# A graph network on one core: the low part of the sixth chunk of G formed by GpSimd in place of VectorE

## The chip, the cores and the metric

The kernel runs on one core of a Trainium2 chip. The metric is device time in microseconds: the median of several executions. A core has TensorE (matmuls; PE in the profile, its weight loads PEld), VectorE (DVE), ScalarE (ACT), GpSimd (POOL) and SyncE (SP, which here only issues DMAs). Each engine runs its own instructions in order and waits on semaphores that other engines count up.

## The reference

The input x is normalised per row and passed through a ReLU, three layers of graph attention with a feed-forward part follow, and x is added at the end. 64 graphs of 128 nodes with 256 features; the hidden width is 1024. Cut to what matters:

```python
for l in range(attn_w.shape[0]):                       # 3 layers
    si = x @ attn_w[l, :d]
    sj = x @ attn_w[l, d:]
    scores = si[:, :, None] + sj[:, None, :] + attn_b[l]
    scores = jnp.where(scores >= 0, scores, 0.2 * scores)
    scores = jnp.where(mask, scores, -jnp.inf)
    attn = jax.nn.softmax(scores, axis=-1)
    agg = jnp.einsum('bij,bjd->bid', attn, x)
    h = layernorm(x + agg, g1[l], beta1[l])
    ff = jax.nn.gelu(h @ W1[l] + b1[l], approximate=False) @ W2[l] + b2[l]
    x = layernorm(h + ff, g2[l], beta2[l])
```

## The kernel before

Four graphs (512 tokens) make an item; there are 16 items in each of the 3 layers, 48 in all. The feed-forward products are made in two parts for precision: h, the weights and G (the gelu's output) are each split into a high part in fp32r and a low part, the difference. A product is then three matmuls: high by high, high by low, low by high.

The hidden width is worked through in 8 chunks of 128 (c = 0 to 7). For each chunk TensorE makes U = W1 h (line 984, six matmuls of 512 columns), ScalarE applies the gelu twice, to G (line 494) and, rounded, to Ghi (line 496), and then Glo = G - Ghi is formed: this is `split_g`, one tensor_tensor of 128 x 512. Two chunks later TensorE multiplies Ghi and Glo by W2 into F (line 1009, twelve matmuls). G has two buffers, so that gelu of chunk c waits until Glo of chunk c - 2 is formed (`wait_glo`); Ghi and Glo have four.

`POOL_CHUNKS = (0, 7)` names the chunks whose Glo GpSimd forms (line 369); VectorE forms the other six (line 699). Each of the two engines counts its own semaphore, `glo_pool` and `glo_ready`.

Between the chunks each engine does what belongs to the items around: the order is written out by hand in the `body` functions. VectorE, while item n is at chunk 4, finishes the second layer norm of the item before, `centre2` (line 738, reads F in PSUM) and `finish2` (line 746, four instructions that read xs and the row of beta2 in SBUF), and in layer 0 the mask of a new input group (line 613). At chunk 5 comes the masking of the scores (line 647), at chunk 6 the leaky ReLU (line 653) and the row maximum (line 659), which ScalarE's exponentials (line 427) wait for; then the residual (line 681) of the next item. GpSimd's order per item is Glo of chunk 0, the reciprocal roots of the layer norms (lines 344 to 357), Hlo of the next item (`split_h`, line 364, two instructions, when ScalarE has made Hhi behind chunk 3), and Glo of chunk 7. In layer 2 it also adds the input to a finished item (`output`, line 383), which SyncE stores; SyncE then loads the next xin, and at the very end VectorE adds a row to the last xin (line 907) before it finishes the last item.

In layer 0, items 0 to 11, each item also takes in a new group: statistics (line 597), normalisation on ScalarE (line 418) and the mask (line 613). At a change of layer VectorE also forms W1lo and W2lo (lines 753 and 759). A layer's middle items run in a loop of two items per pass, with the semaphore values in registers.

Of the kernel before, what the change touches and what calls it, by code (L numbers as in the profile page):

```python
# [17 lines left out]
EPS = 1e-5  # L18
SLOPE = 0.2
BIG = 3.0e38  # L20
POOL_CHUNKS = (0, 7)
LAG = 2
HEAD = 4

# [1 line left out]
def gnn_kernel(nc, x, adj, attn_w, attn_b, W1, b1, W2, b2, g1, beta1, g2, beta2, out):  # L26
# [23 lines left out]
    KH = HID // P  # L50
# [5 lines left out]
    with ExitStack() as ctx:  # L56
# [6 lines left out]
        def sem(name):  # L63
            return ctx.enter_context(nc.semaphore(name))
# [107 lines left out]
        glo_ready = sem("glo_ready")  # L172
        glo_pool = sem("glo_pool")
# [28 lines left out]
        def steps(engine, body):  # L202


            for l in range(L):
                head = 3 if l == 0 else 1
                tail = ITEMS - 5 if l == 0 else ITEMS - 3
                for i in range(head):
                    body(l, i, i % 2)
                with engine.Fori(0, (tail - head) // 2) as j:  # L210
                    body(l, 2 * j + head, 1)
                    body(l, 2 * j + head + 1, 0)
                for i in range(tail, ITEMS):
                    body(l, i, i % 2)

        def at(l, i, off):

            n = l * ITEMS + i + off
            if isinstance(n, int) and not 0 <= n < STEPS:
                return None  # L220
            return n

        def group(l, i, off):
            return (i + off) % ITEMS if isinstance(i, int) else i + off

        def layer(l, i, off):
            return (l * ITEMS + i + off) // ITEMS if isinstance(i, int) else l

        def input_group(l, i, off):

            return i + off if l == 0 and (not isinstance(i, int) or i + off < ITEMS) else None
# [9 lines left out]
        def after(engine, semaphore, value):  # L241

            if not isinstance(value, int) or value > 0:
                engine.wait_ge(semaphore, value)

        def wait_glo(engine, n, c):

            if c in POOL_CHUNKS:
                engine.wait_ge(glo_pool, 2 * n + POOL_CHUNKS.index(c) + 1)
            else:  # L250
                engine.wait_ge(glo_ready, (KH - 2) * n + c)

        block = ctx.enter_context(nc.Block())

# [74 lines left out]
        @block.gpsimd  # L329
        def _(pool):  # L330
            nc.gpsimd.memset(ident[:, :], 0.0).then_inc(s_id, 1)
            nc.gpsimd.memset(mhalf[:, :], -0.5).then_inc(s_id, 1)
            nc.gpsimd.memset(epsc[:, :], EPS).then_inc(s_id, 1)
            nc.gpsimd.memset(mone[:, :], -1.0).then_inc(s_id, 1)
            pool.wait_ge(s_id, 4)
            nc.gpsimd.affine_select(out=ident[:, :], in_=ident[:, :], compare_op=ALU.not_equal, fill=1.0,
                                    base=0, pattern=[[-1, P]], channel_multiplier=1).then_inc(s_id, 1)

            def rstd(n, mv, mv_done, ve, rs, steps_sem):

                pool.wait_ge(mv_done, GPI * (n + 1))
                if steps_sem is in_rs:
                    after(pool, x0_done, GPI * n)
                nc.gpsimd.tensor_tensor(ve[:, :], mv[:, :, 1], epsc[:, :], ALU.add).then_inc(steps_sem, 1)  # L344
                pool.wait_ge(steps_sem, 2 * n + 1)
                nc.gpsimd.tensor_tensor(rs[:, :], ve[:, :], mhalf[:, :], ALU.pow).then_inc(steps_sem, 1)  # L346

            def rstd1(n):

                pool.wait_ge(mv1_done, GPI * (n + 1))  # L350
                after(pool, n1_done, GPI * n)
                nc.gpsimd.tensor_tensor(ve1[:, :], mv1[:, :, 1], epsc[:, :], ALU.add).then_inc(rs1_steps, 1)
                nc.gpsimd.tensor_tensor(nm1[:, :], mv1[:, :, 0], mone[:, :], ALU.mult).then_inc(rs1_steps, 1)
                pool.wait_ge(rs1_steps, 4 * n + 2)
                nc.gpsimd.tensor_tensor(rs1[:, :], ve1[:, :], mhalf[:, :], ALU.pow).then_inc(rs1_steps, 1)
                pool.wait_ge(rs1_steps, 4 * n + 3)
                nc.gpsimd.tensor_tensor(nmr1[:, :], nm1[:, :], rs1[:, :], ALU.mult).then_inc(rs1_steps, 1)  # L357

            def split_h(n, p):

                after(pool, u_ready, KH * (n - 1))
                for k in range(KD):
                    pool.wait_ge(h_act, 2 * (KD * n + k) + 2)
                    nc.gpsimd.tensor_tensor(Hlo[p][:, k, :], hT[:, k, :], Hhi[p][:, k, :].bitcast(F32),  # L364
                                            ALU.subtract).then_inc(h_lo, 1)

            def split_g(n, c):
                pool.wait_ge(gelu_done, 2 * (KH * n + c) + 2)
                nc.gpsimd.tensor_tensor(Glo[c % 4][:, :], G[:, c % 2, :], Ghi[c % 4][:, :].bitcast(F32),  # L369
                                        ALU.subtract).then_inc(glo_pool, 1)  # L370

            rstd(0, mv0, in_mv, ve0, rs0, in_rs)
            rstd(1, mv0, in_mv, ve0, rs0, in_rs)
            rstd1(0)
            rstd(2, mv0, in_mv, ve0, rs0, in_rs)
            split_h(0, 0)
            rstd(3, mv0, in_mv, ve0, rs0, in_rs)

            def output(n, g):

                pool.wait_ge(x_done, GPI * (n + 1))
                pool.wait_ge(s_res, 16 * (g + 1))
                nc.gpsimd.tensor_tensor(xs[:, g, :, :], xs[:, g, :, :], xin[:, :, :], ALU.add).then_inc(o_ready, 1)

            def body(l, i, p):
                nxt, prev = at(l, i, 1), at(l, i, -1)
                split_g(at(l, i, 0), 0)
                if nxt is not None:
                    rstd1(nxt)
                if input_group(l, i, 4) is not None:  # L390
                    rstd(input_group(l, i, 4), mv0, in_mv, ve0, rs0, in_rs)
                if prev is not None:
                    rstd(prev, mv2, mv2_done, ve2, rs2, rs2_steps)
                if nxt is not None:
                    split_h(nxt, 1 - p)
                finished = prev is not None and layer(l, i, -1) == L - 1
                if finished and nxt is None:
                    output(prev, group(l, i, -1))
                split_g(at(l, i, 0), KH - 1)
                if finished and nxt is not None:  # L400
                    output(prev, group(l, i, -1))

            steps(pool, body)
            for b in range(BANKS):
                two = slice(b * PER, (b + 1) * PER)
                pool.wait_ge(mv2_done, GPI * (STEPS - 1) + (b + 1) * PER)
                nc.gpsimd.tensor_tensor(ve2[:, two], mv2[:, two, 1], epsc[:, two], ALU.add).then_inc(rs2_steps, 1)
                pool.wait_ge(rs2_steps, 2 * (STEPS - 1) + 2 * b + 1)
                nc.gpsimd.tensor_tensor(rs2[:, two], ve2[:, two], mhalf[:, two], ALU.pow).then_inc(rs2_steps, 1)
# [3 lines left out]
        def _(act):  # L413
# [72 lines left out]
            def gelu(n, l, c):  # L486

                m = KH * n + c
                act.wait_ge(u_ready, m + 1)
                if c >= 2:  # L490
                    wait_glo(act, n, c - 2)
                elif not isinstance(n, int) or n > 0:
                    wait_glo(act, n - 1, KH + c - 2)
                nc.scalar.activation(G[:, c % 2, :], U[:, c % 2, :], ACT.Gelu, bias=b1c[:, l, c:c + 1]).then_inc(gelu_done, 1)  # L494
                after(act, w2_done, m - 3)
                nc.scalar.activation(Ghi[c % 4][:, :], U[:, c % 2, :], ACT.Gelu, bias=b1c[:, l, c:c + 1]).then_inc(gelu_done, 1)  # L496
# [72 lines left out]
        def _(dve):  # L569
# [126 lines left out]
            def split_g(n, c):  # L696
                m = KH * n + c
                dve.wait_ge(gelu_done, 2 * m + 2)
                nc.vector.tensor_tensor(Glo[c % 4][:, :], G[:, c % 2, :], Ghi[c % 4][:, :].bitcast(F32),  # L699
                                        ALU.subtract).then_inc(glo_ready, 1)  # L700
# [115 lines left out]
            def body(l, i, p):  # L816
# [3 lines left out]
                for c in range(KH):  # L820
                    if c == 3 and prev is not None:
                        dve.wait_ge(bn2, GPI * (prev + 1))
                    if c == 2 and new is not None:
                        dve.wait_ge(in_bn, GPI * (new + 1))
                    if c not in POOL_CHUNKS:
                        split_g(n, c)
# [257 lines left out]
```

## Time and profile before

| what | us |
|---|---|
| median of 3 runs | 1278.56 (1278.07 to 1279.85) |
| the profiled execution | 1279.99 |
| its span | 1278.2 |
| TensorE busy | 1233.0 (96%) |
| VectorE busy | 1149.6 (90%) |
| ScalarE busy | 1064.3 (83%) |
| GpSimd busy | 578.1 (45%) |

A busy share is an average over the whole span. The first 76 us hold the start; layer 0 goes to about 458 us, layer 1 to 864 us, layer 2 to the end. The granted clock of TensorE is 0.995 of full speed over the span. Two Glo splits per item stand on GpSimd (96, mean 1405 ns) and six on VectorE (288, mean 694 ns).

### The profile page before, as it was taken

Reading aid. Unit: us, or ns where it says so; the run is one execution under the profiler, and the core shown is the slowest. Engines: PE = TensorE matmul, PEld = TensorE weight load, DVE = VectorE, ACT = ScalarE, POOL = GpSimd, SP = SyncE. Lnnn points to the kernel's source line nnn. Section 1 sums busy time; section 2 is a strip of 40 time slices with the busy share of each in tenths; the row PEclk is TensorE's granted clock in tenths of the full one; section 3 lists DMA queues with packets and bytes.
Section 4 is the critical chain, followed back from the end, with each engine's and each line's share of the span. In section 5 each row is a group of like instructions: output and inputs, shape, how many; then the busy total and the mean of one; then the engine's idle time right before and its main releaser. Section 6 shows DMA issues by size and latency. Waiting matters only on the chain.

```text
span 1278.2 us, 26875 instructions
## 1 busy us (share of the span) xinstructions
PE 1233.0 (96%) x7936; PEld 1114.4 (87%) x7936; DVE 1149.6 (90%) x2978; ACT 1064.3 (83%) x1945; POOL 578.1 (45%) x538
## 2 busy tenths in 40 slices
PE   4689999999999999999999999999999999999997
PEld 3578998888899989999999999998999999999996
DVE  7889999999999899989998999899989998998755
ACT  4899899889988888888888888888888888888852
POOL 1434445444534453445344434444555555454642
PEclk9999999999999999999999999999999999999999
DMA  7211111111200003000000000000111121111112
GB/s 206 67 42 59 35 33 41 58 33 33 91 9 10 9 18 121 9 8 16 8 8 9 16 8 9 17 10 9 43 47 44 43 72 49 41 58 57 42 34 83
DMA packets 58475, 51.32 MB, mean 40 GB/s; under 512 B 13616, under 2 KB 51376, under 8 KB 58416
## 3 DMA queue, kind: packets, MB, share of 16 engines
q1 hardware_dynamic: 44880, 38.17, 9.9%
q10 hardware_dynamic: 13536, 12.42, 3.4%
q8 instruction: 30, 0.49, 0.2%
q14 instruction: 29, 0.24, 0.1%
HBM read 42.09 MB, written 8.48 MB: 40 GB/s over the span
## 4 chain that ended last, share of the span: by engine, by line
PE 72%; issue 10%; DVE 8%; POOL 3%; ACT 3%; DMA 2%; SPq 1%; DVEq 1%; ACTq 0%; POOLq 0%
PE F L1009 32%; PE U L984 31%; PE T L959 5%; PE T L968 2%; PE T L952 1%; DVE junk L585 1%; DVE Glo L699 1%; DVE xs L746 1%; POOL Hlo L364 1%; DVE xs L738 1%; DVE st L688 1%; DMA ab<-in_L_gnn_attn_b_dram 1%; POOL Glo L369 1%; POOL rs L346 1%; SPq L282 1%
## 5 line engine op out<-in xcount | busy, mean ns | idle before, releaser
L1009 PE MATMUL F<-W2hi,Ghi 128*128 128x256 f32 x1536 | 443.1, 288 | 6.8 <-DVE Glo L699 3.0
L1009 PE MATMUL F<-W2lo,Ghi 128*128 128x256 f32 x1536 | 429.1, 279 | 0.0
L1009 PE MATMUL F<-W2hi,Glo 128*128 128x256 f32 x1536 | 428.7, 279 | 0.0
L494 ACT ACTIVATE G<-U,b1c 128x512 f32<-128x512 f32 x384 | 264.4, 689 | 154.7 <-PE U L984 150.6
L369 POOL TENSOR_TENSOR Glo<-G,Ghi 128x512 fp32r<-128x512 f32 x96 | 134.9, 1405 | 424.1 <-ACT Ghi L496 424.1
L1009 PEld LDWEIGHTS F<-W2hi,Ghi 128*128 128x128 f32 x1536 | 290.0, 189 | 23.0 <-issue 6.0
L1009 PEld LDWEIGHTS F<-W2lo,Ghi 128*128 128x128 f32 x1536 | 290.1, 189 | 13.1
L1009 PEld LDWEIGHTS F<-W2hi,Glo 128*128 128x128 f32 x1536 | 289.6, 189 | 0.0
L699 DVE TENSOR_TENSOR Glo<-G,Ghi 128x512 fp32r<-128x512 f32 x288 | 199.7, 694 | 91.6 <-ACT Ghi L496 91.4
L496 ACT ACTIVATE Ghi<-U,b1c 128x512 fp32r<-128x512 f32 x384 | 263.4, 686 | 0.0
L984 PE MATMUL U<-Hhi,W1hi 128*128 128x512 f32 x768 | 244.1, 399 | 5.7 <-ACT Ghi L496 3.1
L984 PE MATMUL U<-Hlo,W1hi 128*128 128x512 f32 x768 | 240.0, 394 | 0.0
L984 PE MATMUL U<-Hhi,W1lo 128*128 128x512 f32 x768 | 239.2, 393 | 0.0
L585 DVE SCALAR_TENSOR_TENSOR junk<-xs,rows 128x256 bf16<-128x256 f32 x384 | 187.9, 544 | 14.5 <-DVE st L688 11.7
L984 PEld LDWEIGHTS U<-Hlo,W1hi 128*128 128x128 f32 x768 | 144.4, 188 | 32.4 <-POOL Hlo L364 0.3
L984 PEld LDWEIGHTS U<-Hhi,W1lo 128*128 128x128 f32 x768 | 144.7, 188 | 31.7
L344 POOL TENSOR_TENSOR ve<-mv,epsc 128x4 f32<-128x4 f32 x63 | 54.4, 863 | 224.8 <-DVE mv L732 177.8
L364 POOL TENSOR_TENSOR Hlo<-hT,Hhi 128x512 fp32r<-128x512 f32 x96 | 139.9, 1476 | 6.9 <-ACT Hhi L469 6.8
L984 PEld LDWEIGHTS U<-Hhi,W1hi 128*128 128x128 f32 x768 | 117.3, 189 | 7.0 <-issue 6.9
L346 POOL TENSOR_TENSOR rs<-ve,mhalf 128x4 f32<-128x4 f32 x63 | 108.6, 1724 | 4.9
L427 ACT ACTIVATE e<-t,negm 128x128 f32<-128x128 f32 x192 | 98.5, 515 | 13.7 <-DVE negm L659 13.1
L459 ACT ACTIVATE r<-r,nmr,rs 128x256 f32<-128x256 f32 x188 | 97.5, 593 | 5.0 <-POOL nmr L357 4.9
(83 smaller groups left out, 1810.2 us busy)
## 6 DMA issues: line engine op xcount, KB each, us to landing
t<-sj_dram ACTq DMA_DIRECT2D x46, 256.0 KB, 3.1
xs<-in_x_dram SPq DMA_DIRECT2D x16, 512.0 KB, 4.0
xin<-in_x_dram SPq DMA_DIRECT2D x16, 512.0 KB, 3.8
out_dram<-xs SPq DMA_DIRECT2D x15, 512.0 KB, 4.6
adjin<-in_adj_dram SPq DMA_DIRECT2D x16, 256.0 KB, 2.8
W1raw<-in_L_gnn_W_dram SPq DMA_DIRECT2D x3, 1024.0 KB, 9.2
W2raw<-in_L_gnn_W_dram SPq DMA_DIRECT2D x3, 1024.0 KB, 7.7
rows<-in_L_gnn_attn_w_dram SPq DMA_DIRECT2D x3, 256.0 KB, 6.6
```

What stands on the lines that cost most here:

```text
L346: nc.gpsimd.tensor_tensor(rs[:, :], ve[:, :], mhalf[:, :], ALU.pow).then_inc(steps_sem, 1)
L364: nc.gpsimd.tensor_tensor(Hlo[p][:, k, :], hT[:, k, :], Hhi[p][:, k, :].bitcast(F32), ALU.subtract).then_inc(h_lo, 1)
L369: nc.gpsimd.tensor_tensor(Glo[c % 4][:, :], G[:, c % 2, :], Ghi[c % 4][:, :].bitcast(F32), ALU.subtract).then_inc(glo_pool, 1)
L427: nc.scalar.activation(e[:, q, :], t[:, :, q], ACT.Exp, bias=negm[:, q:q + 1], accum_out=den[:, q:q + 1]).then_inc(exp_done, 1)
L459: nc.scalar.activation(rt[:, q, :], rt[:, q, :], ACT.Identity, bias=nmr1[:, q:q + 1], scale=rs1[:, q:q + 1]).then_inc(n1_done, 1)
L494: nc.scalar.activation(G[:, c % 2, :], U[:, c % 2, :], ACT.Gelu, bias=b1c[:, l, c:c + 1]).then_inc(gelu_done, 1)
L496: nc.scalar.activation(Ghi[c % 4][:, :], U[:, c % 2, :], ACT.Gelu, bias=b1c[:, l, c:c + 1]).then_inc(gelu_done, 1)
L585: nc.vector.scalar_tensor_tensor(out=junk[:, k % 2, :], in0=xs[:, g, q, :], scalar=1.0, in1=row(l, a), op0=ALU.mult, op1=ALU.mult, accum_o ...
L699: nc.vector.tensor_tensor(Glo[c % 4][:, :], G[:, c % 2, :], Ghi[c % 4][:, :].bitcast(F32), ALU.subtract).then_inc(glo_ready, 1)
L959: last = nc.tensor.matmul(T[:, q // PER, (q % PER) * D:(q % PER + 1) * D], eT[:, q, :], xs[:, g, q, :], start=True, stop=True, skip_group_ ...
L984: last = nc.tensor.matmul(U[:, c % 2, :], w[:, k, cols], h[:, k, :], start=(at_ == 0), stop=(at_ == len(pairs) - 1))
L1009: last = nc.tensor.matmul(F[:, p, b, d0:d0 + D], g[:, toks], w[:, c, :], start=(c == 0 and q % PER == 0 and at_ == 0), stop=(c == KH - 1 a ...
```

## The change

Chunk 5 joins the chunks whose Glo GpSimd forms. VectorE's loop over the chunks leaves out every chunk in `POOL_CHUNKS`, so it has five splits per item. GpSimd's new one stands behind Hlo and ahead of chunk 7. The values that are waited for follow the new counts.

```diff
-POOL_CHUNKS = (0, 7)
+POOL_CHUNKS = (0, 5, 7)
...
             if c in POOL_CHUNKS:
-                engine.wait_ge(glo_pool, 2 * n + POOL_CHUNKS.index(c) + 1)
+                engine.wait_ge(glo_pool, len(POOL_CHUNKS) * n + POOL_CHUNKS.index(c) + 1)
             else:
-                engine.wait_ge(glo_ready, (KH - 2) * n + c)
+                before_c = sum(1 for at_ in range(c + 1) if at_ not in POOL_CHUNKS)
+                engine.wait_ge(glo_ready, (KH - len(POOL_CHUNKS)) * n + before_c)
...
                 if nxt is not None:
                     split_h(nxt, 1 - p)
+                split_g(at(l, i, 0), 5)
                 finished = prev is not None and layer(l, i, -1) == L - 1
```

VectorE in the loop of layer 0, from chunk 4 on, before (the names are those of the tiles; ISA and REGISTER_ALU rows reckon and wait for semaphore values):

```order
L613 SCALAR_TENSOR_TENSOR masked<-adjin,ident 128x512
L743 ISA
L746 SCALAR_TENSOR_TENSOR xs<-xs,rs,rows 128x256 x4
L698 ISA
L699 TENSOR_TENSOR Glo<-G,Ghi 128x512
L646 REGISTER_ALU
L647 ISA
L647 SCALAR_TENSOR_TENSOR t<-masked,t 128x512
```

The same place in the changed kernel, whose lines there have numbers two higher:

```order
L615 SCALAR_TENSOR_TENSOR masked<-adjin,ident 128x512
L745 ISA
L748 SCALAR_TENSOR_TENSOR xs<-xs,rs,rows 128x256 x4
L648 REGISTER_ALU
L649 ISA
L649 SCALAR_TENSOR_TENSOR t<-masked,t 128x512
```

The split of chunk 5 is gone from between `finish2` and the masking of the scores. GpSimd at the end of an item in the same loop, before:

```order
L364 TENSOR_TENSOR Hlo<-hT,Hhi 128x512
L363 ISA
L364 TENSOR_TENSOR Hlo<-hT,Hhi 128x512
L368 ISA
L369 TENSOR_TENSOR Glo<-G,Ghi 128x512
L368 ISA
L369 TENSOR_TENSOR Glo<-G,Ghi 128x512
```

The first Glo is chunk 7, the second is chunk 0 of the next item. And in the changed kernel, with numbers one higher:

```order
L365 TENSOR_TENSOR Hlo<-hT,Hhi 128x512
L364 ISA
L365 TENSOR_TENSOR Hlo<-hT,Hhi 128x512
L369 ISA
L370 TENSOR_TENSOR Glo<-G,Ghi 128x512
L369 ISA
L370 TENSOR_TENSOR Glo<-G,Ghi 128x512
L369 ISA
L370 TENSOR_TENSOR Glo<-G,Ghi 128x512
```

Chunk 5's split has come in directly behind Hlo; chunk 7 and chunk 0 follow as they did.

## Rows read from the trace of the kernel before

**Rows 1.** Windows: stretch, length, busy us by engine, TensorE clock, DMA

```profile
76.00:357.00 281.00, 280.44 (x1804) 251.46 (x1804) 275.82 (x747) 254.66 (x473) 131.64 (x132) 1.00 0.15 45
...
486.00:864.00 378.00, 378.00 (x2454) 344.00 (x2454) 343.64 (x873) 322.64 (x588) 163.00 (x150) 1.00 0.06 18
```

**Rows 2.** Chain of waits, aggregation on TensorE, items 1, 11, 16, 27: start, us

```profile
98.30 1.91 PE T L959 x8
...
354.12 1.91 PE T L959 x8
...
482.84 1.73 PE T L959 x8
...
760.70 1.73 PE T L959 x8
```

**Rows 3.** Timeline, VectorE, layer 0, item 6: start us, us, instruction

```profile
222.28 1.65 DVE L613 SCALAR_TENSOR_TENSOR masked<-adjin,ident 128x512 int32 x1
223.84 1.66 DVE L746 SCALAR_TENSOR_TENSOR xs<-xs,rs,rows 128x256 f32 x4
225.43 0.67 DVE L699 TENSOR_TENSOR Glo<-G,Ghi 128x512 fp32r<-128x512 f32 x1
226.03 1.03 DVE L647 SCALAR_TENSOR_TENSOR t<-masked,t 128x512 f32<-128x512 f32 x1
227.00 0.67 DVE L699 TENSOR_TENSOR Glo<-G,Ghi 128x512 fp32r<-128x512 f32 x1
227.59 0.67 DVE L653 SCALAR_TENSOR_TENSOR t<-t 128x512 f32<-128x512 f32 x1
228.30 1.08 DVE L659 TENSOR_REDUCE negm<-t 128x4 f32<-128x512 f32 x1
```

**Rows 4.** Timeline, GpSimd, the same item (in brackets: idle before, and its releaser)

```profile
220.83 2.54 POOL L364 TENSOR_TENSOR Hlo<-hT,Hhi 128x512 fp32r<-128x512 f32 x2
227.48 1.95 POOL L369 TENSOR_TENSOR Glo<-G,Ghi 128x512 fp32r<-128x512 f32 x1 [4.11 <-ACT Ghi L496]
```

**Rows 5.** Timeline, ScalarE, the same item: Ghi of chunk 5, gelu 7, first exponential

```profile
221.82 0.70 ACT L496 ACTIVATE Ghi<-U,b1c 128x512 fp32r<-128x512 f32 x1
...
226.14 0.69 ACT L494 ACTIVATE G<-U,b1c 128x512 f32<-128x512 f32 x1 [0.34 <-DVE Glo L699]
...
229.42 0.52 ACT L427 ACTIVATE e<-t,negm 128x128 f32<-128x128 f32 x1 [0.71 <-DVE negm L659]
```

**Rows 6.** Timeline, VectorE, layer 1, item 21

```profile
604.79 2.33 DVE L746 SCALAR_TENSOR_TENSOR xs<-xs,rs,rows 128x256 f32 x4
```

**Rows 7.** Timeline, GpSimd, the same item

```profile
602.66 3.00 POOL L364 TENSOR_TENSOR Hlo<-hT,Hhi 128x512 fp32r<-128x512 f32 x2
...
610.60 1.29 POOL L369 TENSOR_TENSOR Glo<-G,Ghi 128x512 fp32r<-128x512 f32 x1 [4.94 <-ACT Ghi L496]
```

**Rows 8.** Timeline, VectorE, first item of layer 1

```profile
466.12 1.21 DVE L759 TENSOR_TENSOR W2lo<-W2raw,W2hi 128x1024 fp32r<-128x1024 f32 x1
467.25 0.68 DVE L699 TENSOR_TENSOR Glo<-G,Ghi 128x512 fp32r<-128x512 f32 x1
```

**Rows 9.** Timeline, GpSimd, line 355 at the start, and in rows 8's stretch

```profile
29.76 1.01 POOL L355 TENSOR_TENSOR rs<-ve,mhalf 128x4 f32<-128x4 f32 x1
...
466.32 1.88 POOL L355 TENSOR_TENSOR rs<-ve,mhalf 128x4 f32<-128x4 f32 x1
```

**Rows 10.** Timeline, TensorE, first item of layer 1

```profile
467.38 0.39 PE L1009 MATMUL F<-W2hi,Ghi 128*128 128x256 f32 x1 [1.46 <-DVE W2lo L759]
```

**Rows 11.** Timeline, VectorE, the end of the span

```profile
1259.74 1.66 DVE L746 SCALAR_TENSOR_TENSOR xs<-xs,rs,rows 128x256 f32<-128x256 f32 x4
...
1268.30 1.23 DVE L907 TENSOR_TENSOR xin<-xin,rows 128x1024 f32<-128x1024 f32 x1 [3.48 <-DMA xin<-in_x_dram]
```

**Rows 12.** Timeline, ScalarE, Ghi of chunk 5 of the last item

```profile
1259.61 0.68 ACT L496 ACTIVATE Ghi<-U,b1c 128x512 fp32r<-128x512 f32 x1
```

**Rows 13.** Timeline, GpSimd, its last add

```profile
1261.48 2.78 POOL L383 TENSOR_TENSOR xs<-xs,xin 128x1024 f32<-128x1024 f32 x1 [4.25 <-DVE xs L746]
```

## The prediction

> **What bounds the kernel now.** I read stretches first, then the chain of waits for the period of an item, then the timelines of one item. In layers 1 and 2 TensorE does not stop: it is busy in all 378 us of the stretch from 486 to 864, VectorE in 90.9% of it [rows 1]. The aggregation on TensorE (line 959), once per item, comes every 25.26 us there: (760.70 - 482.84) / 11 [rows 2]. Shorter than that an item cannot get by this change, since TensorE's work stays.
>
> Layer 0, items 1 to 11, where the next inputs are prepared too, is different. VectorE is busy for 275.82 of 281 us, 98.2% [rows 1], and an item takes (354.12 - 98.30) / 10 = 25.58 us [rows 2]. The 0.32 us above 25.26, ten times, are about 3.2 us. How VectorE leads is seen in item 6: its rows follow each other without a gap from 222.28 to 229.38 [rows 3], and ScalarE waits for it twice, 0.34 us before gelu 7 (for Glo of chunk 5, since G has two buffers) and 0.71 us before the exponentials (for the maximum, line 659) [rows 5]. So in these items what VectorE gains or loses is the time of the item, down to 25.26. The same holds at the two changes of layer, where TensorE waits 1.46 us for W2lo [rows 10], and in the tail.
>
> **What goes.** One of VectorE's six splits per item, 48 in all. It takes 0.67 us, and the next instruction starts 0.60 us after it (225.43 to 226.03) [rows 3]: -0.60 us of VectorE. GpSimd has room for it: behind Hlo it waits 4.11 us for chunk 7 [rows 4]. Ghi of chunk 5 ends at 222.52 [rows 5], before Hlo does at 223.37 [rows 4], so the new split starts right behind Hlo. Alone such a split takes GpSimd 1.29 us [rows 7]. It would be ready at about 225.1 instead of 226.10, so that gelu 7 need not wait for it. More counters in the loops (three per item in place of two) change waits of TensorE and ScalarE only in their values; the loop's items in layer 1 run at the same 25.26 as the others, with such register work in them, and I cost it at nothing. If that cover were gone it would be some tens of ns per item.
>
> **What it costs VectorE.** The place is bad. The mask (line 613) takes 1.65 us and ends 0.56 after Hlo (223.93 against 223.37) [rows 3, 4], and the four instructions of line 746 take 1.66 us alone but 2.33 when they start under an Hlo that ends at 605.66 [rows 3, 6, 7]. Both read two operands in SBUF. The maximum, with one, takes its 1.08 us under GpSimd's split [rows 3, 4]. In turn Glo of chunk 7 takes 1.95 us instead of 1.29 and ends 1.17 after line 653 does [rows 3, 4]. So a split on GpSimd and a two-operand instruction on VectorE run one after the other. Behind Hlo VectorE has only such instructions: line 613, four of line 746, 647, 699, 653 [rows 3].
>
> The first price, in item 6: line 613 gets the port behind Hlo and ends at 223.93; the new split ends 1.17 later, at 225.10; the first of line 746, held back, ends some 0.27 after that (in rows 6 the four end at 607.12, three more at a spacing of 0.40 behind the first, which is thus at 605.93, and Hlo ended at 605.66), so at 225.37 instead of 224.31. That is +1.06, less 0.60: **+0.46 us** for everything from line 647 on. Bounds: +0.07 if the hold is only the 0.67 us by which rows 6 (2.33) exceed rows 3 (1.66), where line 746 came upon an Hlo half done, and +0.57 with a whole 1.17. I take 0.46; it is what these rows give for this order.
>
> The Trainium skill, page "Perfetto Trace Analysis", section "Optimizing Scalar/DVE Operations", says that work taken from VectorE to GpSimd might not help, because both share a read port. The rows above agree and give its price: by the page alone the sum is open, by the rows it is +0.46.
>
> The second price comes from chunk 7. Now gelu 7 starts when Glo 5 ends, so GpSimd's split of chunk 7 (227.48) always comes 0.11 before line 653 (227.59), while line 699 holds the port, and lets line 653 go first: it holds nothing back [rows 3, 4]. After the change gelu 7 is 0.34 earlier [rows 5] and that split is asked for at 227.14; VectorE is 0.46 later, its line 647 from 226.49 to 227.52, line 699 from 227.46, line 653 from 228.05. The split then waits 0.32 us before line 699 would start and 0.91 before line 653. GpSimd's line 355 [rows 8, 9], which came 0.93 us before VectorE's next start (466.32 against 467.25), did get its turn between lines 759 and 699: it takes 1.01 us alone and ended at 468.20, so it began near 467.2, while line 699 ended only at 467.93. I take it that GpSimd's split goes first here as well. Line 699 then ends 1.17 + 0.56 after line 647 instead of 0.61: **+1.12 us**. It stays so from item to item, since both sides count from the maximum of the item before. In items 1 and 2 ScalarE does not yet wait and chunk 7 comes too late for this; items 3 to 11 pay it.
>
> The Trainium skill, page "SBUF — State Buffer", section "Who interferes with whom", has it that the pair is an exclusive lock and whoever issues first keeps the other out. Line 653 going ahead of an earlier split in rows 3 and 4 shows that it is decided again when a holder lets go; by the page's order alone the second price would be paid too.
>
> **The sum.** Layer 0: 2 x 0.46 + 9 x 1.58 = 15.1. Changes of layer: VectorE's run from line 746 to W2lo is later by 0.46 each, twice 0.5 = 0.9. Layers 1 and 2: nothing; with line 746 ending at 607.12 and the spacing of rows 3 behind it (2.83 us from the start of line 699 to the end of line 653, less a 0.07 overlap) line 653 ends near 609.9 and with 0.46 more near 610.35, still before chunk 7's split at 610.60 [rows 3, 6, 7], and VectorE's 9% of idle time takes up the 0.46. If that margin of some 0.2 us were not there, GpSimd would wait some tenths, which TensorE does not see for two chunks. Tail: Ghi of chunk 5 of the last item ends at 1260.29 [rows 12], so the new split falls into line 746 (1259.74 to 1261.40) [rows 11]. GpSimd's last add (line 383), which waited for line 746, ends at 1264.26 now [rows 13]; then come the load of xin and VectorE, which waits 3.48 us for it [rows 11]. Line 746 ends 1.06 later, at 1262.46, and the add, without line 699 in its way, takes some 2.4 (2.78 less the 0.4 it lost there): 1264.9, +0.6. Item 0: VectorE waits there for other things, nothing. Together 15.1 + 0.9 + 0.6 = **+16.6 us**. The profiled execution took 1279.99 us with a span of 1278.2; the median of the three runs is 1278.56, 1.4 lower. So 1296.6 for a run like the profiled one and 1295.2 at the median: I say **1295**.
>
> **Rivals.**
> *Only the first price.* If chunk 7's split still finds line 653 ahead of it, layer 0 costs 11 x 0.46 = 5.1, with 0.9 and 0.6 that is +6.6: 1285. For it speaks that VectorE did go first with 0.11 us between them [rows 3, 4]; against it the 0.3 to 0.9 us that there are then.
> *Faster: VectorE is not held back.* If the new split ran while VectorE does something with one SBUF operand, its 0.60 us would be a pure gain: 25.58 - 0.60 is below 25.26, so layer 0 gains its 3.2, the layer changes 2 x 0.6, the tail loses 0.2: 1274. It decides by what stands behind Hlo on VectorE; the mean hold must be under 0.6 us, and rows 3 show no such instruction before 228.30.
> *No change.* A hold of about 0.6 us, near the lower bound above, gives within 2.5 us of 1278.6. In what follows "within 0.2%" means 1276.0 to 1281.1, which is what a measurement of this kernel can tell from no change.
> *VectorE keeps the port* through its whole run, and GpSimd gets it only at line 659. Then VectorE gains 0.60, but Glo 5 ends near 227.66 + 1.17 = 228.8, and gelu 7, which now starts at 226.14 [rows 5], comes 2.7 later and the exponentials some 2 us later, in 11 items: 1300 or more. Against it stands line 355 [rows 8, 9].
>
> **Chances.** Both prices 0.50, only the first 0.22, faster 0.13, no change 0.09, VectorE keeps the port 0.06. The range from 1276 to 1299 leaves out the faster case and the last, 0.19. Slower 0.50 + 0.22 + 0.06 = 0.78, within 0.2% 0.09, faster 0.13.
>
> **What would show it.** Right: line 746's four instructions near 2.7 us (or the first above 1.1) in items without a hold before, in every layer; items 3 to 11 of layer 0 at some 27 us, the later ones at 25.26; one of lines 699 and 653 near 1.8 us in layer 0; no wait of gelu 7 for Glo; the wait of the exponentials for the maximum longer. Wrong: line 746 unchanged, or chunk 5's split on GpSimd at 2.5 us and more (then VectorE kept the port), or layers 1 and 2 off 25.26.

## The result: 1.15% slower

| | before | after |
| --- | --- | --- |
| time, median of the runs | 1279.20 us (4 runs, 1278.07 to 1280.58) | 1293.95 us (4 runs, 1293.11 to 1295.27) |
| profiled execution, its span | 1279.99 us, 1278.2 us | 1294.74 us, 1292.9 us |
| VectorE busy | 1149.6 us (90%) | 1176.4 us (91%) |
| GpSimd busy | 578.1 us (45%) | 642.0 us (50%) |

The ratio of after to before is 1.0115, with an interval from 1.0103 to 1.0127. The line numbers of the changed kernel are two higher on VectorE, ScalarE and TensorE (699 is now 701, 746 is 748, 647 is 649, 653 is 655, 659 is 661, 613 is 615), one higher on GpSimd.

The page of the changed kernel: busy time of the engines, and the two groups of splits (busy time in us, mean in ns of one, then idle time ahead of them).

```profile
PE 1236.9 (96%) x7936; PEld 1115.4 (86%) x7936; DVE 1176.4 (91%) x2930; ACT 1062.4 (82%) x1945; POOL 642.0 (50%) x586
...
L370 POOL TENSOR_TENSOR Glo<-G,Ghi 128x512 fp32r<-128x512 f32 x144 | 207.2, 1439 | 371.9 <-ACT Ghi L498 371.8
...
L701 DVE TENSOR_TENSOR Glo<-G,Ghi 128x512 fp32r<-128x512 f32 x240 | 177.3, 739 | 78.5 <-ACT Ghi L498 78.0
```

VectorE has 48 splits fewer. Those it kept take 739 ns in the mean, where 288 took 694: nine of them, all in layer 0, take 1.72 to 1.75 us, and nearly all others their 0.68 as before. VectorE's busy time includes its waiting for GpSimd to leave the read port that both share: it rose by 26.8 us, though 48 splits of 0.6 to 0.7 us are gone. The stretches show where that matters (columns as in [rows 1]):

```profile
76.00:357.00 281.00, 271.18 (x1728) 240.75 (x1727) 276.27 (x714) 242.16 (x453) 140.11 (x137) 1.00 0.14 44
499.00:877.00 378.00, 378.00 (x2457) 344.03 (x2455) 348.70 (x857) 321.45 (x589) 181.13 (x166) 1.00 0.06 19
```

In layer 0 TensorE stands idle for 9.8 of 281 us, where it was idle for 0.6. VectorE is full as before, but does less: 714 instructions in place of 747 in the same 281 us. In layer 1 TensorE has no gap in 378 us, as before. The chain of waits has the period of an item (aggregation on TensorE, [rows 2]):

```profile
98.41 1.90 PE T L961 x8
...
123.78 1.91 PE T L961 x8
...
392.96 1.73 PE T L961 x8
...
496.69 1.73 PE T L961 x8
...
774.55 1.73 PE T L961 x8
```

The first period of layer 0 is 25.37 us; the eleven from 98.41 to 392.96 average 26.78 (25.58 over ten before); the eleven from 496.69 to 774.55 are 25.26, unchanged.

Item 6 on VectorE, the same place as [rows 3]:

```profile
227.24 1.66 DVE L615 SCALAR_TENSOR_TENSOR masked<-adjin,ident 128x512 int32 x1
228.82 2.70 DVE L748 SCALAR_TENSOR_TENSOR xs<-xs,rs,rows 128x256 f32 x4
231.44 1.06 DVE L649 SCALAR_TENSOR_TENSOR t<-masked,t 128x512 f32<-128x512 f32 x1
232.42 1.73 DVE L701 TENSOR_TENSOR Glo<-G,Ghi 128x512 fp32r<-128x512 f32 x1
234.07 0.68 DVE L655 SCALAR_TENSOR_TENSOR t<-t 128x512 f32<-128x512 f32 x1
234.79 1.05 DVE L661 TENSOR_REDUCE negm<-t 128x4 f32<-128x512 f32 x1
```

On GpSimd ([rows 4]), where the second row is the new split:

```profile
225.80 2.55 POOL L365 TENSOR_TENSOR Hlo<-hT,Hhi 128x512 fp32r<-128x512 f32 x2
228.30 1.75 POOL L370 TENSOR_TENSOR Glo<-G,Ghi 128x512 fp32r<-128x512 f32 x1
232.20 1.41 POOL L370 TENSOR_TENSOR Glo<-G,Ghi 128x512 fp32r<-128x512 f32 x1 [2.14 <-ACT Ghi L498]
```

On ScalarE ([rows 5]): gelu 7, its Ghi, and the first exponential.

```profile
230.85 0.69 ACT L496 ACTIVATE G<-U,b1c 128x512 f32<-128x512 f32 x1
231.44 0.68 ACT L498 ACTIVATE Ghi<-U,b1c 128x512 fp32r<-128x512 f32 x1
...
235.88 0.53 ACT L429 ACTIVATE e<-t,negm 128x128 f32<-128x128 f32 x1 [2.46 <-DVE negm L661]
```

These rows show both prices. The new split is held by the mask and ends at 230.05, 1.15 us after it (228.90). The four instructions of line 748 then take 2.70 us in place of 1.66 [rows 3]. Gelu 7 no longer waits for Glo of chunk 5. So chunk 7's split comes while line 649 runs (232.20), goes ahead of line 701, and line 701 takes 1.73 us in place of 0.67. The exponentials wait 2.46 us for the maximum; it was 0.71.

The delay of the maximum (start of line 659 before, 661 after) adds up from item to item:

| item | before | after | later by | new in this item |
| --- | --- | --- | --- | --- |
| 1 | 99.88 | 100.41 | 0.53 | 0.5 |
| 2 | 125.46 | 126.14 | 0.68 | 0.14 |
| 3 | 151.40 | 153.48 | 2.08 | 1.40 |
| 4 | 176.94 | 180.50 | 3.56 | 1.48 |
| 6 | 228.30 | 234.79 | 6.49 | 1.49 |
| 11 | 356.23 | 370.13 | 13.90 | 1.46 |
| 12 | 380.41 | 394.44 | 14.03 | 0.12 |

Items 3 to 11 add 1.47 each in the mean (13.90 less 0.68, over 9). In layer 0 line 701 is held (1.72 to 1.75 us) in exactly these nine. Item 2 is the last before them, and the order there is the old one; the splits of VectorE and of GpSimd are:

```profile
124.83 0.68 DVE L701 TENSOR_TENSOR Glo<-G,Ghi 128x512 fp32r<-128x512 f32 x1
125.43 0.68 DVE L655 SCALAR_TENSOR_TENSOR t<-t 128x512 f32<-128x512 f32 x1
```

```profile
125.16 2.11 POOL L370 TENSOR_TENSOR Glo<-G,Ghi 128x512 fp32r<-128x512 f32 x1 [2.69 <-ACT Ghi L498]
```

GpSimd's split was asked for 0.27 us before line 655, and still line 655 went first.

In layer 1 the hold is there too; it goes into VectorE's idle time. Line 748 takes 3.37 us (2.33 in [rows 6]), held twice, by Hlo and by the split behind it:

```profile
618.64 3.37 DVE L748 SCALAR_TENSOR_TENSOR xs<-xs,rs,rows 128x256 f32 x4
```

```profile
616.51 3.00 POOL L365 TENSOR_TENSOR Hlo<-hT,Hhi 128x512 fp32r<-128x512 f32 x2
619.47 1.46 POOL L370 TENSOR_TENSOR Glo<-G,Ghi 128x512 fp32r<-128x512 f32 x1
```

At the first change of layer W2lo starts 0.38 us later in its item than before (8.23 us after the item's first matmul, 7.85 before), but TensorE's wait for it is as long as in [rows 10]: the 0.38 had already gone into an earlier wait. The exponentials wait 0.67 us for the maximum (0.28 before), so ScalarE's Ghi of chunk 0 comes later, and TensorE waits 0.70 us for it (0.32 before):

```profile
478.13 0.71 PE L986 MATMUL U<-Hhi,W1hi 128*128 128x512 f32 x2 [0.70 <-ACT Ghi L498]
...
481.23 0.38 PE L1011 MATMUL F<-W2hi,Ghi 128*128 128x256 f32 x1 [1.47 <-DVE W2lo L761]
```

The tail has VectorE's line 748 longer by 1.05 and its wait for xin the same ([rows 11]):

```profile
1273.91 2.71 DVE L748 SCALAR_TENSOR_TENSOR xs<-xs,rs,rows 128x256 f32<-128x256 f32 x4
...
1283.06 1.22 DVE L909 TENSOR_TENSOR xin<-xin,rows 128x1024 f32<-128x1024 f32 x1 [3.41 <-DMA xin<-in_x_dram]
```

Line 748 starts 14.17 us later than line 746 did, line 909 starts 14.76 later than line 907: the tail costs 0.59. From the start of the first matmul of an item on TensorE to the next, the first item of layer 1 takes 27.95 us (27.55 before), that of layer 2 27.99 (27.56). TensorE's item 13 starts at 395.95 (382.49), item 1 at 76.15 (76.06): layer 0 costs 13.4. With 0.40 + 0.43 and 0.59 that is 14.8, against 14.7 of span.

### The profile page after: what moved, and what is told of

Its sections match the earlier page's. It is cut to its first block, busy times and chain, and to the rows that moved or that the text cites. A ratio compares the mean times of both kernels' runs of the same rounds, so it can differ in the third digit from the quotient of the medians.

```text
span 1292.9 us, 26875 instructions
## 1 busy us (share of the span) xinstructions
PE 1236.9 (96%) x7936; PEld 1115.4 (86%) x7936; DVE 1176.4 (91%) x2930; ACT 1062.4 (82%) x1945; POOL 642.0 (50%) x586
## 4 chain that ended last, share of the span: by engine, by line
PE 71%; issue 10%; DVE 9%; POOL 4%; ACT 2%; DMA 2%; SPq 1%; DVEq 0%; POOLq 0%; ACTq 0%
PE F L1011 31%; PE U L986 31%; PE T L961 5%; PE T L970 2%; DVE xs L748 1%; PE T L954 1%; POOL Glo L370 1%; DVE junk L587 1%; DVE xs L740 1%; DVE Glo L701 1%; POOL rs L347 1%; POOL Hlo L365 1%; DVE masked L615 1%; DMA ab<-in_L_gnn_attn_b_dram 1%; DVE r L683 1%
## 5 line engine op out<-in xcount | busy, mean ns | idle before, releaser
L370 POOL TENSOR_TENSOR Glo<-G,Ghi 128x512 fp32r<-128x512 f32 x144 | 207.2, 1439 | 371.9 <-ACT Ghi L498 371.8
L986 PE MATMUL U<-Hhi,W1hi 128*128 128x512 f32 x768 | 245.1, 401 | 14.7 <-ACT Ghi L498 12.1
L701 DVE TENSOR_TENSOR Glo<-G,Ghi 128x512 fp32r<-128x512 f32 x240 | 177.3, 739 | 78.5 <-ACT Ghi L498 78.0
L587 DVE SCALAR_TENSOR_TENSOR junk<-xs,rows 128x256 bf16<-128x256 f32 x384 | 188.2, 545 | 14.8 <-DVE st L690 11.7
L748 DVE SCALAR_TENSOR_TENSOR xs<-xs,rs,rows 128x256 f32 (+1 forms) x188 | 148.5, 847 | 0.0
```

Of the source, the lines that this page charges most:

```text
L587: nc.vector.scalar_tensor_tensor(out=junk[:, k % 2, :], in0=xs[:, g, q, :], scalar=1.0, in1=row(l, a), op0=ALU.mult, op1=ALU.mult, accum_o ...
L748: nc.vector.scalar_tensor_tensor(out=xs[:, g, q, :], in0=xs[:, g, q, :], scalar=rs2[:, q:q + 1], in1=row(l, BE2), op0=ALU.mult, op1=ALU.ad ...
L986: last = nc.tensor.matmul(U[:, c % 2, :], w[:, k, cols], h[:, k, :], start=(at_ == 0), stop=(at_ == len(pairs) - 1))
```

## The experiments

Each was timed beside runs of the kernel before on the same chip; the ratio is to those, with its interval. The kernel before had medians of 1279.31, 1279.63, 1279.79 and 1277.92 us there.

### Where the cost is: layer 0 alone, layers 1 and 2 alone

On the kernel before; chunk 5 has a semaphore of its own, so that either engine can count it.

```diff
+                if l == 0:
+                    split_g(at(l, i, 0), 5)
...
-                    if c not in POOL_CHUNKS:
+                    if c not in POOL_CHUNKS and not (c == 5 and l == 0):
```

> GpSimd forms chunk 5 in layer 0 alone; in layers 1 and 2 VectorE does, as before. Theory (holds between GpSimd's splits and VectorE's two-operand instructions, paid where VectorE leads, which is layer 0): nearly all of the changed kernel's +14.7 us stays; the traces put +13.4 us ahead of item 13, so about 1292.5 against 1279.2 of before. Rival 1 (GpSimd's own slower split, its result or its queue coming late, is the cost, the same in all 48 items): a third, about +5. Rival 2 (the added counting and waits in the loops): about +5, since 8 of 30 loop items lie in layer 0.

The second kernel has `l > 0` in both places.

> GpSimd forms chunk 5 in layers 1 and 2 alone. Theory: 25.26 us per item stay, only the change from layer 1 to 2 (+0.4; that from 0 to 1 has its line 746 in layer 0's last item) and the tail (+0.5) pay: about +1, 1280. Rivals 1 and 2: two thirds of +14.7, about +10.

Layer 0 alone: 1292.97 us, ratio 1.0102 (1.0085 to 1.0119). Layers 1 and 2 alone: 1280.09 us, 1.0003 (0.9994 to 1.0013). All of the cost that can be measured comes with the split in layer 0 (its first change of layer, 27.95 us, included). In layers 1 and 2, where VectorE has time to spare, the same split costs nothing that the interval shows; in the profiled execution the change from layer 1 to 2 takes 27.99 us (27.56 before).

### The hold itself: four columns in place of 512

```diff
+                cut = slice(0, 4 if c == 5 else TOK)
-                nc.gpsimd.tensor_tensor(Glo[c % 4][:, :], G[:, c % 2, :], Ghi[c % 4][:, :].bitcast(F32),
+                nc.gpsimd.tensor_tensor(Glo[c % 4][:, cut], G[:, c % 2, cut], Ghi[c % 4][:, cut].bitcast(F32),
```

> The changed kernel, but GpSimd's split of chunk 5 covers 4 of its 512 columns (the rest of Glo of chunk 5 keeps what chunk 1 left there, so that part of the product is another). Order, waits and counts are those of the changed kernel. Theory: without the long read nobody is held, VectorE is relieved of 0.60 us per item, layer 0 comes to 25.26 us per item: -3.2, layer changes -1: about 1275. Rival 1: also back at about before, 1279 or a little less. Rival 2 (counting and waits): stays at about 1294.

This kernel leaves out 508 of the 512 columns of Glo of chunk 5. 1276.74 us, ratio 0.9979 (0.9969 to 0.9989). GpSimd and VectorE at item 6 of this kernel:

```profile
221.28 0.57 POOL L371 TENSOR_TENSOR Glo<-G,Ghi 128x4 fp32r<-128x4 f32 x1
```

```profile
221.71 1.66 DVE L749 SCALAR_TENSOR_TENSOR xs<-xs,rs,rows 128x256 f32 x4
```

Same instruction, same waits, same place, only short: line 749 is not held (1.66), and the change is 17 us better. The move as such, with its counters, costs nothing; how long the port is taken decides. It is also about the most that the move could give: the items 1 to 11 of layer 0 come to 25.36 to 25.43 us, not to 25.26.

### The hold without the move: a subtraction more that nobody needs

The kernel before, and behind Hlo GpSimd forms hT less Hhi into a tile that nobody reads.

```diff
+                    nc.gpsimd.tensor_tensor(spare[:, :], hT[:, 1, :], Hhi[1 - p][:, 1, :].bitcast(F32),
+                                            ALU.subtract).then_inc(spare_done, 1)
```

> The kernel before, all six splits on VectorE; GpSimd does an extra subtraction of the same size behind Hlo (hT less Hhi into a spare tile), which nobody waits for and which lies in its idle 4 us. Theory: the first price by itself, +1.06 us per item of VectorE in layer 0 (line 746 held back) without the 0.60 saved, and no second price, because gelu 7 still waits for VectorE's chunk 5 and chunk 7's split so still comes 0.1 us before line 653: 11 x 1.06 less the 1.4 us or so that the first items absorb, about +10, and +1 at each change of layer: about 1291. Lines 699 and 653 behind line 647 are not held. Rival 1 (late results of GpSimd): no change, 1279, since nothing that anyone waits for moves. Rival 2: no change.

1295.22 us, ratio 1.0126 (1.0109 to 1.0143), more than expected. Layer 0 did as expected: the maximum is 1.00 to 1.09 us later in each of the items 5 to 11, the whole hold, with no 0.60 us saved. VectorE and GpSimd, first in item 5, then in the first item of layer 1 (line 703 is Glo, 657 the leaky ReLU, 651 the masking of the scores, 371 GpSimd's Glo):

```profile
205.42 0.69 DVE L703 TENSOR_TENSOR Glo<-G,Ghi 128x512 fp32r<-128x512 f32 x1
206.02 0.69 DVE L657 SCALAR_TENSOR_TENSOR t<-t 128x512 f32<-128x512 f32 x1
...
465.64 1.05 DVE L651 SCALAR_TENSOR_TENSOR t<-masked,t 128x512 f32<-128x512 uint8 x1
466.61 1.75 DVE L703 TENSOR_TENSOR Glo<-G,Ghi 128x512 fp32r<-128x512 f32 x1
```

```profile
205.89 1.98 POOL L371 TENSOR_TENSOR Glo<-G,Ghi 128x512 fp32r<-128x512 f32 x1 [3.45 <-ACT Ghi L500]
...
466.53 1.29 POOL L371 TENSOR_TENSOR Glo<-G,Ghi 128x512 fp32r<-128x512 f32 x1 [3.36 <-ACT Ghi L500]
```

In item 5 chunk 7's split falls under line 703 and line 657 goes first: no second price. In layer 1's first item it falls under line 651 and line 703 is held: the second price appears, though it came only 0.08 us ahead. The two first items of layers 1 and 2 take 29.65 and 28.48 us (27.55 and 27.56 before), 3.0 us more together where 2 had been reckoned. That is 1 us of the 4 by which the time exceeds the expectation; where the rest lies is not shown, and the profiled execution took 1293.88 us.

### The second price taken away

The changed kernel, but GpSimd's split of chunk 7 waits until the leaky ReLU is done.

```diff
+                last = at(l, i, 3)
+                if last is not None:
+                    pool.wait_ge(max_steps, 3 * last + 2)
                 split_g(at(l, i, 0), KH - 1)
```

> The changed kernel, but GpSimd's split of chunk 7 also waits for line 653 of the same item, so that it runs beside the maximum, which has one operand. Theory: the second price (1.1 us in items 3 to 11) is gone and the first stays, 11 x 0.46 less what the first items absorb: +4 in layer 0, +1.3 for layer changes and tail: about 1284.5. Rival 1: a later chunk 7 makes it slower than 1294.

1286.17 us, ratio 1.0047 (1.0032 to 1.0063). VectorE at item 6 of this kernel (line 704 is Glo):

```profile
230.96 0.67 DVE L704 TENSOR_TENSOR Glo<-G,Ghi 128x512 fp32r<-128x512 f32 x1
231.56 0.68 DVE L658 SCALAR_TENSOR_TENSOR t<-t 128x512 f32<-128x512 f32 x1
```

No split of GpSimd is ahead of them, line 704 takes its 0.67 us, and the maximum now gets later by 0.33 to 0.48 per item (items 3 to 11) in place of 1.47. So the first price alone is 0.43 in the mean and the second 1.04. Why the kernel is 1.7 us above the expectation is not settled: its first items of layers 1 and 2 take 28.17 us each (27.95 and 27.99 in the changed kernel), which makes 0.4. In its profiled execution TensorE's item 1 also starts 1.6 us later than in the changed kernel, but that execution is itself 1.6 us above the median.

### Another neighbour behind Hlo

VectorE's first statistics of an input group (`statistics0`, line 597, reads one operand) are taken an item earlier, to stand between `centre2` and the mask; `newer` is the group that is due one item after `new`. This is done on the kernel before, on the changed kernel, and on the kernel before from item 1 on only, which leaves the start of the program as it was; the cut is from the first two:

```diff
-                        if new is not None:
+                        if start:
                             statistics0(new)
...
                             centre2(prev, group(l, i, -1), 1 - p, layer(l, i, -1))
+                        if newer is not None:
+                            statistics0(newer)
```

On the kernel before:

> The kernel before (chunk 5 on VectorE), but the moments of a new input group (line 597, four instructions with one operand in SBUF, 1.4 us) are taken one item earlier and stand between line 738 and the mask, under GpSimd's Hlo. Theory: the mask is no longer held for about 1.0 us by Hlo, VectorE falls below TensorE's 25.26 us in layer 0, so its 3.2 us are won: about 1276, and the mask takes 0.7 us. Rival 1 (GpSimd's late results cost, not holds): 1279, since VectorE does the same instructions.

On the changed kernel:

> The changed kernel with the moments moved as in the other run, between line 738 and the mask. Theory: one hold less (Hlo's second part meets the moments), the one by the new split stays; VectorE needs some 0.66 us less per item than in the kernel before, layer 0 comes to about 25.3 us per item and the split of chunk 7 comes behind line 653 again, so no second price: -3.2 in layer 0, +1.3 for layer changes and tail, about 1277.5. Rival 1: stays near 1294.

On the kernel before, from item 1 on:

> The kernel before, with VectorE's first statistics (bn_stats of the left half) of a new group taken one item earlier and placed under GpSimd's split behind Hlo, as in e5_moments_under_hlo, but only from item 1 on: the start of the program stays as it was. My theory: VectorE's two-operand instruction that the split behind Hlo would hold is replaced by one that reads one operand, nothing is held, the items of layer 0 come to about 25.4 us and the span of items 1 to 12 falls by about 1.9 us as it did in e5; with the start unharmed about 1277.7 us in all. Rival: the start-up was not what hid the gain in e5, and the time stays at 1279.5 us.

| kernel | time | ratio |
| --- | --- | --- |
| before, statistics moved | 1279.46 us | 0.9998 (0.9988 to 1.0007) |
| after, statistics moved | 1280.22 us | 1.0003 (0.9994 to 1.0012) |
| before, moved from item 1 on | 1278.31 us | 0.9990 (0.9981 to 0.9999) |

The changed kernel with the statistics there, VectorE and GpSimd at item 6 (the first row of GpSimd's is the new split, the second chunk 7):

```profile
221.33 1.40 DVE L599 BATCH_NORM_STATS2 st<-xs 128x6 f32 x4
222.65 1.43 DVE L615 SCALAR_TENSOR_TENSOR masked<-adjin,ident 128x512 int32 x1
224.00 1.66 DVE L748 SCALAR_TENSOR_TENSOR xs<-xs,rs,rows 128x256 f32 x4
```

```profile
222.24 1.29 POOL L370 TENSOR_TENSOR Glo<-G,Ghi 128x512 fp32r<-128x512 f32 x1
227.09 1.90 POOL L370 TENSOR_TENSOR Glo<-G,Ghi 128x512 fp32r<-128x512 f32 x1 [3.56 <-ACT Ghi L498]
```

The new split now runs in its 1.29 us beside the statistics, line 748 takes 1.66, chunk 7's split is back under line 701 (line 655 goes first), and 13.7 us of the change's 14.8 are gone (1293.95 to 1280.22), with chunk 5 still on GpSimd. So the cost is not that GpSimd is slower at a split, but what VectorE executes beside it. But nothing is gained over the kernel before either, and without the change the same move is at least as good: the mask there takes 0.67 us in place of the 1.65 of [rows 3], and the items of layer 0 come to 25.4 us. The expectation of the first kernel missed in time: in its profiled execution TensorE's items 1 to 11 are 1.85 us shorter together (279.34 in place of 281.19), as expected, but the median shows 0.2. The third kernel's median shows 1.5. Their intervals overlap, so between 0 and 2 us is what can be said.

### The other end: chunk 5 late

The changed kernel, but the wait of the second price's experiment stands ahead of chunk 5's split.

> The changed kernel, but GpSimd's split of chunk 5 waits for line 653 and so holds nothing back. This is what it would be if VectorE had kept the port. VectorE saves its 0.60 us per item, but gelu 7 waits for the late Glo: in layer 0 the exponentials come some 2 us later per item, about +17; in layers 1 and 2 gelu 7 is 1.3 us later, which TensorE may or may not see: 1295 to 1310.

1346.48 us, ratio 1.0523 (1.0507 to 1.0539), far outside what was expected. The profile's groups, TensorE's second matmul, and ScalarE's gelu 7 in layer 1 of this kernel:

```profile
L1014 PE MATMUL F<-W2hi,Ghi 128*128 128x256 f32 x1536 | 439.8, 286 | 24.3 <-POOL Glo L370 21.3 <-DVE Glo L704 3.0
```

```profile
666.62 0.69 ACT L499 ACTIVATE G<-U,b1c 128x512 f32<-128x512 f32 x1 [3.35 <-POOL Glo L370]
```

Gelu 7 waits for the G buffer that chunk 5's split reads, 3.35 us, and nearly all items of all three layers take 26.5 to 26.9 us: layers 1 and 2, which take up a hold of 1 us, do not take up this. This later place on GpSimd is no way out of the hold; moving VectorE's work is.

### Does the kind of instruction decide the handover?

In the kernel before, VectorE's split of chunk 6 (line 699 ahead of the leaky ReLU) is written as the kind of instruction that line 647 is.

```diff
+                if c == 6:
+                    nc.vector.scalar_tensor_tensor(Glo[c % 4][:, :], G[:, c % 2, :], 1.0,
+                                                   Ghi[c % 4][:, :].bitcast(F32), ALU.mult,
+                                                   ALU.subtract).then_inc(glo_ready, 1)
```

> The kernel before; only VectorE's split of chunk 6 (line 699, ahead of the leaky ReLU) is written as G times 1.0 less Ghi in one SCALAR_TENSOR_TENSOR in place of a TENSOR_TENSOR: same operands, same size, same place, same result. It asks why VectorE's line 653 always goes ahead of GpSimd's split that was asked for under line 699, while line 699 always gives way to one that was asked for under line 647, a SCALAR_TENSOR_TENSOR. Theory A, the kind of instruction that holds the port decides: GpSimd's split of chunk 7, which comes some 0.1 us before line 653, now goes first, line 653 takes about 1.7 us in the items 4 to 11 of layer 0 and the time rises by some 8 us to 1287. Theory B, the kind does not matter (it is what follows, or when exactly it comes): line 653 stays at 0.68 us, GpSimd's split at 1.95, and the time at 1279.6.

1278.18 us beside 1277.92, ratio 0.9999 (0.9989 to 1.0008). VectorE at item 6 (line 700 is the split) and GpSimd:

```profile
225.54 0.67 DVE L700 SCALAR_TENSOR_TENSOR Glo<-G,Ghi 128x512 fp32r<-128x512 f32 x1
226.14 0.68 DVE L653 SCALAR_TENSOR_TENSOR t<-t 128x512 f32<-128x512 f32 x1
```

```profile
226.02 1.96 POOL L369 TENSOR_TENSOR Glo<-G,Ghi 128x512 fp32r<-128x512 f32 x1 [4.11 <-ACT Ghi L496]
```

GpSimd's split came 0.12 us ahead and line 653 still went first, in all eight items in which they met so. This is theory B: the kind of line 699 is not what decides.

### A version that beats both

The kernel before with the statistics moved from item 1 on, and in the first item of layers 1 and 2 VectorE forms W2lo before the remaining six dots of that item.

```diff
+                        if first_of_layer(l, i) and not start:
+                            w2_lo(l, 0, 4)
                         if last is not None and not start:
                             dots(last, group(l, i, 3), layer(l, i, 3), range(1, GPI))
-                        if first_of_layer(l, i):
-                            w2_lo(l, 2 if start else 0, 4)
+                        if start:
+                            w2_lo(l, 2, 4)
```

> As e10_moments_from_item1, and in the first item of layers 1 and 2 VectorE forms the low part of W2's first chunks ahead of the remaining dots of that item, where its inputs are ready. My theory: TensorE's wait for W2lo at each layer change (1.46 us at 467.38 in the kernel before, and a smaller one behind it) goes, some 1.8 us at each of the two changes: 1274 to 1276 us. Rival: the dots, now later, become what TensorE waits for, and the layer changes stay near 27.5 us: as e10.

1275.42 us, ratio 0.9963 (0.9949 to 0.9977). VectorE and TensorE in the first item of layer 1:

```profile
462.28 1.19 DVE L759 TENSOR_TENSOR W2lo<-W2raw,W2hi 128x1024 fp32r<-128x1024 f32 x1
...
463.74 1.51 DVE L585 SCALAR_TENSOR_TENSOR junk<-xs,rows 128x256 bf16<-128x256 f32 x1
```

```profile
465.11 0.36 PE L1014 MATMUL F<-W2hi,Ghi 128*128 128x256 f32 x1
```

W2lo starts at 462.28 in place of 466.12 [rows 8] (3.14 us earlier in its item, which itself starts 0.69 earlier), the dots come behind it, one of them held by a GpSimd split for 1.51 us, and TensorE's wait of 1.46 us [rows 10] is gone: the two first items of a layer take 26.07 and 26.14 us in place of 27.55 and 27.56.

## Why the time was right, and which reason was not

**1295 was forecast, 1293.95 came, through the two holds that were named. The rule by which the second was argued does not hold.**

*The first price* (+0.46, a hold of 1.06): mask first, the split 1.15 behind it, line 748 held, 2.70 in place of 1.66, a hold of 1.04. Less the 0.60 saved that is 0.44, which the kernel with the second price taken away shows by itself (0.33 to 0.48). Of the bounds, +0.07 and +0.57, the upper was nearer.

*The second price* (+1.12, items 3 to 11): line 701 is followed by its neighbour after 1.65 us (232.42 to 234.07) in place of 0.60, so 1.05; the experiment gives 1.04; it is there in exactly items 3 to 11. **The step that failed is its reason.** The prediction argued from how long GpSimd's split had waited: 0.11 us in [rows 3, 4] had been too little, 0.32 to 0.91 would do. In item 2 0.27 us were too little, in item 11 0.21 were enough, at the layer change of the kernel with the extra subtraction 0.08 were. The outcome goes with the pair of VectorE's instructions between which the split arrives. In the traces of before, after and ten of the experiments (all but the rewritten split), 55 of GpSimd's splits were asked for while line 699 (by whatever number) ran and line 653 came next, up to 0.53 us ahead of it: VectorE went first each time. 19 were asked for under line 647 with line 699 next, 0.08 to 0.85 us ahead: GpSimd went first each time. It also went first each time where it was asked for under the mask with line 746 next (45 cases, 0.43 to 0.53 us ahead) and under one of line 746's four instructions with another of them next (172 cases, 0.16 to 0.26 us ahead). So line 699 with line 653 behind it is the exception, and [rows 3, 4], from which the prediction took what is too little, show the exception. The change brings gelu 7 0.34 us forward and VectorE 0.44 back, and that carries the split from under one line to under the other. The forecast of this step fell right because the prediction had counted the split as waiting before line 699; that the waiting time pointed the same way was luck. Its second support, line 355 [rows 8, 9], was weak: line 699 took its plain 0.68 us there.

*The sum of layer 0* (15.1): 13.4, the one term of the sum that was mis-sized by more than some tenths. The nine items cost 1.47 and not 1.58, which makes 1.0; items 1 and 2 cost 0.64 and not 0.92; and TensorE lost 0.5 less than the 13.9 by which VectorE's maximum was late. From item 13 on the maximum is 13.87 later and TensorE's items start 13.46 later: the 0.4 between them is the first price of the item itself, which these items take up, and the last 0.1 is the later start of item 1.

*The rest.* Changes of layer 0.46 each: 0.40 and 0.43, but the wait of TensorE that grew is the one for Ghi of chunk 0, not the one for W2lo that the prediction looked at. Tail 0.6: 0.59. Layers 1 and 2 nothing: 25.26, and 1280.09 us by experiment. Counters nothing: shown by the kernel with four columns. No wait of gelu 7 for Glo: so. The forecast built on the median of three runs before, 1278.56; with the fourth it is 1279.20. So the sum was 1.9 too large (16.6 against 14.7 of span), of which 1.2 shows in the time.

*The rivals.* "Only the first price", 1285: the kernel that takes the second away gives 1286.17. "Faster", 1274: with the hold nearly gone it is 1276.74, because the items come to 25.4 and not to 25.26, and the first items of layers 1 and 2 to 27.34, 0.2 less and not 0.6; what keeps them there was not tried. "VectorE keeps the port", 1300 or more: the late chunk 5 shows the same kind of delay and takes 1346.

## What to carry to other kernels

An operation taken off a full engine is worth what it leaves there less what its new place takes back: on GpSimd, look first at what VectorE executes in the same stretch, and count one hold of nearly its whole length (here 1.04 us for an operation of 1.29) each time it falls between two instructions there that read two operands in SBUF. Where two streams only just pass each other, ask which pair of instructions they meet between before and after the change, since a shift of some tenths can turn a handover for good. A busy share does not show such a hold; the mean length of an unchanged instruction does.

## What had not been expected of the hardware

Which of VectorE and GpSimd gets the port next did not go by how long GpSimd had waited, but by the pair of instructions on VectorE: line 699 with line 653 behind it kept GpSimd's split out in all 55 cases, and the three other pairs counted above let it in, in all 19, 45 and 172. Line 653 itself can be held: behind line 647 directly, as at the start of the program (57 us), it took 1.60 to 1.62 us in the same traces, with GpSimd 0.33 to 0.39 ahead. There it begins 0.03 us after line 647 ends; behind line 699 it begins 0.07 to 0.09 before line 699 ends. That line 699 is another kind of instruction than line 647 is not the reason, as the rewritten split of chunk 6 shows. No split was asked for under line 699 with another two-operand instruction next, so which of the two lines makes the exception, and why, stays open.

The Trainium skill, page "SBUF — State Buffer", section "Who interferes with whom", says that issue order and not the shape of an operation decides who blocks. For the first of two that meet, the traces agree: GpSimd's split under the mask waits for it. At the handover from one VectorE instruction to the next they agree in the 19, 45 and 172 cases, in which GpSimd had asked before the next instruction began and went first. For line 699 with line 653 behind it they do not: there GpSimd asked up to 0.53 us earlier and lost each time.
